# Graph attention block: w_heads times a_heads on VectorE, layer-2 score terms from the features, six LayerNorm passes on ScalarE

**Trace summary.** How to read it: one execution, slowest core, us unless ns; L and a number is a source line. 1 busy time by engine, 2 the same in 40 slices (tenths; PEclk the granted TensorE clock), 3 DMA queues, 4 the chain that set the end, 5 groups by cost and what they waited for, 6 DMA issues and landing times. The chain is left out here.

```text
span 139.2 us, 2705 instructions; the slowest of 8 cores (137.6 to 139.2 us)
## 1 busy us (share of the span) xinstructions
PE 124.8 (90%) x882; PEld 117.0 (84%) x882; DVE 107.7 (77%) x325; ACT 96.5 (69%) x236; POOL 75.4 (54%) x93
## 2 busy tenths in 40 slices
PE   6989999999999979999999998999899997995700
PEld 6689888889999959999999997999899987984700
DVE  6304889999999997999554979462999668999791
ACT  4106338999999998999999999699745566351000
POOL 4005606177886096393699595059934703436361
PEclk9965589999999999999999999999999999999985
DMA  3999596011020000000000000000000110011112
GB/s 95 220 283 325 155 347 242 2 32 46 0 75 5 0 0 0 5 2 0 2 5 2 0 0 0 5 0 0 0 5 0 38 38 2 5 38 38 38 38 75
DMA packets 3907, 7.52 MB, mean 54 GB/s; under 512 B 563, under 2 KB 1587, under 8 KB 3766
## 3 DMA queue, kind: packets, MB, share of 16 engines
q1 hardware_dynamic: 3748, 7.35, 16.3%
q10 hardware_dynamic: 146, 0.01, 0.1%
HBM read 6.31 MB, written 1.05 MB: 53 GB/s over the span
## 5 line engine op out<-in xcount | busy, mean ns | idle before, releaser
L319 POOL TENSOR_TENSOR att<-att,inv 128x512 f32<-128x512 f32 x16 | 17.0, 1067 | 16.1 <-DVE inv L903 16.1
L333 POOL TENSOR_TENSOR ht_lo<-elu_w,ht_hi 128x512 fp32r<-128x512 f32 x15 | 19.4, 1301 | 8.1 <-ACT ht_hi L581 8.1
L481 PE MATMUL bank<-wo_hi,ht_hi 128*128 128x260 f32 x64 | 19.0, 297 | 1.0 <-DVE f_sp L869 1.0
L393 PE MATMUL bank<-pt_hi,proj_hi 128*128 128x256 f32 x64 | 18.6, 291 | 0.7 <-issue 0.7
L481 PE MATMUL bank<-wo_lo,ht_hi 128*128 128x260 f32 x64 | 18.1, 283 | 0.0
L481 PE MATMUL bank<-wo_hi,ht_lo 128*128 128x260 f32 x64 | 18.0, 282 | 0.0
L393 PE MATMUL bank<-pt_lo,proj_hi 128*128 128x256 f32 x64 | 18.0, 282 | 0.0
L393 PE MATMUL bank<-pt_hi,proj_lo 128*128 128x256 f32 x64 | 18.0, 281 | 0.0
L636 ACT ACTIVATE att<-att,negmax 128x256 f32<-128x256 f32 x32 | 16.0, 506 | 0.0
L917 DVE SCALAR_TENSOR_TENSOR elu_w<-bank,elu_w 128x512 f32<-128x512 f32 x16 | 10.8, 680 | 4.5 <-ACT elu_w L662 4.4
L393 PE MATMUL bank<-wh_hi,xt_hi 128*128 128x512 f32 x32 | 13.5, 422 | 0.0
(11 more groups left out here) (142 smaller groups left out, 402.2 us busy)
## 6 DMA issues: line engine op xcount, KB each, us to landing
x_buf<-in_x_t SPq DMA_DIRECT2D x4, 256.0 KB, 8.9
raw_b<-in_w_heads_t SPq DMA_DIRECT2D x2, 512.0 KB, 6.9
raw_a<-in_w_heads SPq DMA_DIRECT2D x4, 256.0 KB, 8.1
raw_b<-in_w_out SPq DMA_DIRECT2D x1, 1024.0 KB, 6.6
x_buf<-in_x_rows SPq DMA_DIRECT2D x4, 256.0 KB, 4.6
out_y<-raw_a SPq DMA_DIRECT2D x8, 128.0 KB, 1.9
raw_a<-in_w SPq DMA_DIRECT2D x1, 512.0 KB, 7.0
elu_w<-in_adj SPq DMA_DIRECT2D x1, 256.0 KB, 8.4
```

What stands on the lines that cost most here:

```text
L319: nc.gpsimd.tensor_tensor(att[:, s, :, :], att[:, s, :, :], inv[:, s, :].unsqueeze(2).broadcast_to([P, NC, N]), ALU.mult).then_inc(probs_d ...
L333: nc.gpsimd.tensor_tensor(flat(ht[1][:, s, :, :]), elu_w[:, (i - 1) % ELU_SLOTS, :], flat(ht[0][:, s, :, :]), ALU.subtract).then_inc(h_lo_ ...
L393: mm = nc.tensor.matmul(ps, lhs(a, i), rhs(b, i), start=(start and i == 0 and j == 0), stop=(last_stop and i == n - 1 and j == 2))
L481: mm = nc.tensor.matmul(ps[:, 0:VN], ht[s][:, slot, oc, mc * P:(mc + 1) * P], wo[t][:, k, :], start=(k == 0 and j == 0), stop=(k == KC - 1 ...
```

**Old kernel.**

- time, median of 3 runs: 142.14 us (141.27 to 142.15)
- profiled execution: 141.03 us, span 139.2 us on its slowest core
- TensorE matmul, busy: 124.8 us (90%)
- VectorE, busy: 107.7 us (77%)
- ScalarE, busy: 96.5 us (69%)
- GpSimd, busy: 75.4 us (54%)
- read from HBM: 6.31 MB

**Task.**

```python
h = elu(gat_heads(x, adj, W_heads, a_heads))            # 4 heads, concatenated: [B, N, 1024]
out = elu(gat_heads(h, adj, W_out[None], a_out[None]))  # 1 head: [B, N, 256]
y = relu(out @ w1 + b1) @ w2 + b2 + out
x = layernorm(x + layernorm(y) * gamma + beta)

def gat_heads(x, adj, W, a):
    Wh = einsum('bnf,hfo->bhno', x, W)
    f1 = einsum('bhno,ho->bhn', Wh, a[:, :O])
    f2 = einsum('bhno,ho->bhn', Wh, a[:, O:])
    e = leaky(f1[:, :, :, None] + f2[:, :, None, :], 0.01)
    e = where(adj > 0, e, -1e9)
    return einsum('bhnm,bhmo->bhno', softmax(e), Wh)
```

**Modification.** The host no longer supplies the transposed copy. a_heads is laid out as a row, TensorE spreads it over all partitions with four products (`a_rows`), and VectorE forms w_heads times a_heads with 16 multiply-and-sum reductions (`u_heads`). In layer 2 the weights keep 256 columns, and VectorE forms f1 and f2 from the projected features and a_out with two reductions for each of the eight tiles (`f2_cols`); `u_out` and `out_cols` are gone. The mask, the bias rows and one more split of w_heads move from VectorE to GpSimd. In `ffn_out` the residual is added by two transposes of the unsplit fp32 tile instead of four products with an identity. The last LayerNorm pass of graphs 0 to 2 runs on ScalarE, with the shift -mean * rstd made on VectorE; graph 3's stays on VectorE. Ten fewer warm-up products are run. The orders of all engines and the bank table are new (shown in part).

```diff
-WARM_UP, WARM_UP_BANK = 24, 7
+WARM_UP, WARM_UP_BANK = 14, 7
...
+        f2pad = sb("f2pad", [P, 2, NC, P], F32)
-        wo = pair("wo", [P, KC, VN])
+        wo = pair("wo", [P, KC, O])
...
             load_x_t(0)
-            load_w_heads_t(0)
-            load_w_heads_t(1)
             for k in range(4):
...
-            sp.wait_ge(u_ready, 2)
+            sp.wait_ge(a_ready, H)
             sp.dma_start(raw_wo, w_out).then_inc(wo_loaded, 16)
-            sp.wait_ge(wh_lo_dve, 2)
-            sp.wait_ge(wh_lo_pool, 2)
+            sp.wait_ge(wh_lo_dve, 1)
+            sp.wait_ge(wh_lo_pool, 3)
+            sp.wait_ge(u_done, 4)
+            sp.dma_start(a_out_b[:, :], a_out.partition_broadcast(P)).then_inc(ao_loaded, 16)
...
+            def masks():
+                pool.wait_ge(adj_loaded, 16)
+                nc.gpsimd.tensor_scalar(flat(mask[:, :, :]), raw_adj, 0.0, MASKED, ALU.is_le,
+                                        ALU.mult).then_inc(masks_made, 1)
+
+            def bias_rows():
+
+                pool.wait_ge(b12_loaded, 16)
+                pool.wait_ge(rows_made, 1)
+                link(nc.gpsimd.tensor_copy(b12_hi, raw_b12), 7)
+                link(nc.gpsimd.tensor_scalar(b12_hi, b12_hi, row_w[0:2, 2:3], None, ALU.mult), 8)
+                nc.gpsimd.tensor_tensor(b12r[0:2, :], raw_b12, b12_hi, ALU.add).then_inc(bias_made, 1)
...
-            wheads_lo(2), wheads_lo(3), xt_lo(1), wout_lo(0), norm(0, 0), xt_lo(2), norm(0, 1), norm(0, 2), wout_lo(1)
+            wheads_lo(1), wheads_lo(2), wheads_lo(3), xt_lo(1), masks(), bias_rows(), xt_lo(2), norm(0, 0), norm(0, 1)
...
-            def u_heads(half):
-
-                ps = bank[BANK["u",]] if half else take("u")
-                pe.wait_ge(wh_t_loaded[half], 16)
-                if half == 0:
-                    pe.wait_ge(a_loaded, 16)
-                w_t = raw_b[:, :].rearrange("p (h c f) -> p h c f", h=H, c=OC)
-                for h in range(HALF * half, HALF * (half + 1)):
-                    for fc in range(FC):
-                        col = 2 * (H * fc + h)
-                        for oc in range(OC):
-                            mm = nc.tensor.matmul(ps[:, col:col + 2], w_t[:, h, oc, fc * P:(fc + 1) * P],
-                                                  a_heads_c[:, oc, h, :], start=(oc == 0), stop=(oc == OC - 1))
-                mm.then_inc(u_ready, 1)
+            def a_rows(q):
+
+                ps = take("a", q)
+                pe.wait_ge(a_loaded, 16)
+                nc.tensor.matmul(ps[:, :], ones_r[0:1, 0:P].bitcast(F32), a_heads_row[:, 2 * q * O:2 * (q + 1) * O],
+                                 start=True, stop=True).then_inc(a_ready, 1)
...
-                    pe.wait_ge(wh_lo_pool if half else wh_lo_dve, FC)
+                    pe.wait_ge(wh_lo_dve, 1)
+                    pe.wait_ge(wh_lo_pool, 3 if half else 1)
...
-                nc.tensor.matmul(ps[:, 0:O], ones_r[:, 0:P], b12r[:, O:2 * O], start=True, stop=False)
+                for oc in range(OC):
+                    nc.tensor.matmul(ps[:, oc * P:(oc + 1) * P],
+                                     elu_o[:, g % 2, oc * N + c * P:oc * N + (c + 1) * P], ident[:, :],
+                                     start=(oc == 0), stop=False, is_transpose=True)
+                nc.tensor.matmul(ps[:, 0:O], ones_r[:, 0:P], b12r[:, O:2 * O], start=False, stop=False)
                 split_product(ps[:, 0:O], lambda s, i: rt[s][:, g % FFN_SLOTS, i, rows],
-                              lambda s, i: w12s[s][:, 1, i, :], OC, start=False, last_stop=False)
-                for oc in range(OC):
-                    for s in range(2):
-                        mm = nc.tensor.matmul(ps[:, oc * P:(oc + 1) * P], ot[s][:, g % FFN_SLOTS, oc, rows],
-                                              ident_r[:, :], start=False, stop=(oc == OC - 1 and s == 1))
-                mm.then_inc(r_ready, 1)
+                              lambda s, i: w12s[s][:, 1, i, :], OC, start=False).then_inc(r_ready, 1)
...
-            out_rows(), u_heads(0), u_heads(1), project(0, 0), f_rows(0), project(0, 1), project(0, 2), project(0, 3)
-            scores(0, 0), scores(0, 1), f_rows(1), scores(0, 2), project(1, 0), scores(0, 3), project(1, 1)
...
+            a_rows(0), a_rows(1), a_rows(2), a_rows(3), project(0, 0), project(0, 1), project(0, 2), f_rows(0)
+            project(0, 3), f_rows(1), project(1, 0), scores(0, 0), scores(0, 1), scores(0, 2), project(1, 1)
...
-                act.wait_ge(po_done[mc], H * (g + 1))
-                if g == 0 and mc == 0:
-                    act.wait_ge(out_made, 1)
-                if g >= 2 and mc == 0:
-                    act.wait_ge(f2_ready, g - 1)
+                act.wait_ge(f2_sums_done, NC * g + mc + 1)
                 ps = bank[BANK["v", g, mc]]
                 copy(v[0][:, g % V_SLOTS, mc, :], ps[:, 0:O]).then_inc(v_hi_done, 1)
-                copy(f2pad[:, g % 2, mc, 0:FCOLS], ps[:, O:VN]).then_inc(f2_cols_done, 1)
...
+                    act.wait_ge(r_ready, NC * (g - 1))
...
+            def norm_out(g, c):
+                act.wait_ge(shift2_done, NC * g + c + 1)
+                nc.scalar.activation(ln[:, g % 2, c, :], ln[:, g % 2, c, :], ACT.Identity, scale=rs2[:, g, c:c + 1],
+                                     bias=shift2[:, g, c:c + 1]).then_inc(ln2_done, 1)
...
+            def u_heads(k):
+
+                half, c = k // FC, k % FC
+                dve.wait_ge(wh_loaded[k], 16)
+                dve.wait_ge(a_ready, HALF * (half + 1))
+                if k >= 2:
+                    dve.wait_ge(u_done, k - 1)
+                for h in range(HALF * half, HALF * (half + 1)):
+                    for j in range(2):
+                        ins = nc.vector.tensor_tensor_reduce(
+                            u_terms[:, 4 * (k % 2) + 2 * (h % HALF) + j, :], bank[BANK["a", h]][:, j * O:(j + 1) * O],
+                            raw_wh[:, c, h * O:(h + 1) * O], 1.0, 0.0, ALU.mult, ALU.add, u_sum[:, c, h, j:j + 1])
+                ins.then_inc(u_done, 1)
...
-            def u_out(k):
-
-                if k == 0:
-                    dve.wait_ge(wo_loaded, 16)
-                    dve.wait_ge(ao_ready, 1)
-                    dve.wait_ge(wh_lo_dve, 2)
-                    dve.wait_ge(wh_lo_pool, 2)
-                else:
-                    dve.wait_ge(uo_done, k)
-                for j in range(2):
-                    ins = nc.vector.tensor_tensor_reduce(uo_terms[:, j, :], bank[BANK["ao",]][:, j * O:(j + 1) * O],
-                                                         raw_wo[:, k, :], 1.0, 0.0, ALU.mult, ALU.add,
-                                                         uo_sum[:, k, j:j + 1])
-                ins.then_inc(uo_done, 1)
-
-            def out_cols():
-
-                dve.wait_ge(uo_done, KC)
-                hi, lo = (w[:, :, O:VN].rearrange("p k (j e) -> p k j e", e=2) for w in wo)
-                for e in range(2):
-                    ins = nc.vector.tensor_copy(hi[:, :, :, e], uo_sum[:, :, :])
-                ins.then_inc(uo_hi_done, 1)
-                dve.wait_ge(uo_hi_done, 1)
-                dve.wait_ge(wo_lo_done, 2)
-                nc.vector.memset(f2pad, 0.0)
-                for e in range(2):
-                    ins = nc.vector.tensor_tensor(lo[:, :, :, e], uo_sum[:, :, :], hi[:, :, :, e], ALU.subtract)
-                ins.then_inc(out_made, 1)
...
+            def f2_cols(g, mc):
+
+                n = NC * g + mc
+                dve.wait_ge(po_done[mc], H * (g + 1))
+                if n == 0:
+                    dve.wait_ge(ao_loaded, 16)
+                    dve.wait_ge(wh_lo_pool, 3)
+                else:
+                    dve.wait_ge(f2_cols_done, n)
+                if g >= 2 and mc == 0:
+                    dve.wait_ge(f2_ready, g - 1)
+                cols = f2pad[:, g % 2, mc, 0:FCOLS].rearrange("p (j e) -> p j e", e=2)
+                for j in range(2):
+                    ins = nc.vector.tensor_tensor_reduce(f2_terms[:, j, :], bank[BANK["v", g, mc]][:, 0:O],
+                                                         a_out_b[:, j * O:(j + 1) * O], 1.0, 0.0, ALU.mult, ALU.add,
+                                                         cols[:, j, 0:1])
+                ins.then_inc(f2_sums_done, 1)
+                dve.wait_ge(f2_sums_done, n + 1)
+                nc.vector.tensor_copy(cols[:, :, 1], cols[:, :, 0]).then_inc(f2_cols_done, 1)
...
+            def shift(g, c):
+                dve.wait_ge(rs2_done, NC * g + c + 1)
+                nc.vector.scalar_tensor_tensor(out=shift2[:, g, c:c + 1], in0=mv2[:, g, c, 0:1], scalar=-1.0,
+                                               in1=rs2[:, g, c:c + 1], op0=ALU.mult, op1=ALU.mult).then_inc(shift2_done, 1)
...
-            setup_dve(), xt_lo(0), wheads_lo(0), wheads_lo(1), masks(), u_split(), bias_rows(), project_lo(0, 0)
-            f_split(0), factors(0), project_lo(0, 1), u_out(0), project_lo(0, 2), u_out(1), logits(0, 0)
```

(73 more changed lines are left out.)

156 lines of the change are left out of this document (43 added, 113 removed), and 31 rows, old and new, of the table BANK.

**Estimate beforehand.** TensorE was taken to bound the middle, with ScalarE close behind. From 142.14 us, 4.2 off for the start, 1.5 off the end and 0.5 added in graph 3's chain gave 136.9 us, range 134.0 to 139.8.

**Outcome.** Run time went down by 3.4%.

| | before | after |
|---|---|---|
| median | 141.94 us (141.27 to 142.15) | 137.0 us (136.67 to 137.08) |
| ratio of the times | | 0.9655 (95% interval 0.9617 to 0.9693) |
| profiled span, slowest core | 139.2 us | 135.0 us |
| TensorE matmul, busy | 124.8 us | 120.8 us |
| VectorE, ScalarE, GpSimd, busy | 107.7, 96.5, 75.4 us | 110.4, 99.7, 82.2 us |

A forecast was written before the change was run, and what follows sets the result against it.

The forecast's parts named there:

- the start: Start of the kernel: without the 1 MB transposed load, weights come 3.2 us earlier, projecting starts near 9.6 us, saving 4.2 us.
- the layer-2 sums: Layer 2 on VectorE: 16 reductions lost, 16 others gained later, plus small copies; level in sum, about 0.5 us more in chain.
- the clock will probably still be at half speed there, as it was before, with the same cost: At the first projections, near 9.6 us: TensorE's clock still at half speed, costing the same as before.
- which has room: GpSimd: it has room to take over the mask and biases; no time was put on this.
- graph 3's chain: Last graph: VectorE's later layer-2 reductions and small copies add about 0.5 us to its chain.
- The residual's transposes and the six LayerNorm passes: End of the kernel: 16 transposes replace 32 identity products, six 432 ns passes leave VectorE; 1.5 us off.
- The strongest way to a slower kernel: VectorE's start reductions end at 15 us, scores start no earlier, second-layer reductions delay v, GpSimd's additions stall norms; about 144 us.

**Why the prediction came so near, and where its steps were wrong.**

The forecast was 136.9 us and 137.0 was measured, but the terms of the sum were not right one by one: the start brought less than forecast, the layer-2 sums cost more, and a shorter middle of the stream, which the sum did not hold, made up for both. That the total came within 0.1 us is luck.

The start was forecast to save 4.2 us, by a load of 1 MB less and a first projection at 9.6 us; it is worth 1.7. With the transposed load, TensorE's products, the 24 warm-up products and the old division of small work put back, the kernel took 138.73 us. The mechanism was right: without the 1 MB the splits that the first projection needs are ready at 7.5 to 9.8 us, and cores whose `a_rows` (the products that spread a_heads) were short begin to project at 8.3 to 9.6 us, as forecast or earlier. Two steps failed. The forecast put TensorE's own instructions ahead of the projections at nothing, and it held that "the clock will probably still be at half speed there, as it was before, with the same cost". The change puts eight one-row instructions of 512 columns there and takes ten warm-up products away. On cores 1, 2, 6 and 7 these eight take 7.19 us, on the others 3.8 to 4.1, and so the first projection waits for TensorE itself, until 11.71 us, only 1.0 to 2.1 us sooner than before (12.7 to 13.8 us, by core). Nor was the cost of the lower clock the same: on core 1 products start every 0.43 us from 11.71 to 17.42 us, 5.7 us long, against 4.4 on the slowest core before (13.78 to 18.2). With this, and one `f_rows` more ahead of it, the first transposition is only 1.0 us earlier. With 24 warm-up products in place of 14 no core had the long form (7.19 us), all spans came within 0.9 us, and the time was 136.2 us; so the new start without the cut in the warm-up is worth 2.5 us (138.73 to 136.2), of which the cut takes 0.8 back. The Trainium skill says in "TensorE: Matmul & The Clock Gate", section "What's actually happening", that "the default state is throttled, and activity releases the throttle"; the trace agrees: the 14 warm-up products, of 256 columns, start every 0.21 us on every core, and products of 256 columns in the middle every 0.12.

On cores 0, 3 and 5, which have the short form, a second thing took a part of the lead: the four factor products R on VectorE (scalings of a 128x256 tile that the scores need), 1.38 us before, took 3.96 us on core 3 and 2.33 on core 0, and TensorE waited 2.4 and 1.6 us for them. On core 3 its granted clock was then 0.66 from 21 to 26 us, and that core, first to project at 8.34 us, ended last, at 135.0. The mask and bias rows had moved to GpSimd, "which has room"; on core 3 the last of the bias rows and the split of x behind it were running then, on core 0 that split alone. With the bias rows moved behind another operation the factors of graph 0 took 1.38 us again and those of graph 1 took 2.72. So GpSimd had the time, but not without cost to VectorE. The Trainium skill's page "SBUF — State Buffer", section "Who interferes with whom", says that VectorE and GpSimd share a pair of ports as an exclusive lock, and that a tensor_scalar of VectorE can take it; the trace agrees, with one such instruction at 2660 ns against 406. But freeing the factors gave no time (138.18 us, 1.2 slower): six of the eight cores had the long `a_rows` in that run and no wait for the factors, and the rows now delayed GpSimd's first normalization, for which TensorE then waited 1.0 us.

The layer-2 sums were forecast as level work with 0.5 us more in graph 3's chain. Left out of the new kernel, they take 2.2 us off (134.78 us), about the sum of three waits (2.3 us) of TensorE before the transposition of the score columns; graphs 1 and 2 pay, too, not only graph 3. Left out of the old kernel they take about 0.5 us off (ratio 0.9963, 0.9912 to 1.0014). So this term was mis-sized at 0.5: the reductions moved from where TensorE hardly waited for VectorE to between two of its own steps, and cost 2.2 us there.

The forecast did not name the columns: products of 256 columns instead of 260, 192 of them, took 23.19 us instead of 24.22, 1.0 us of TensorE's own time. From one start to the next it is 117 ns instead of 120 in the median, which accounts for 0.6 of this; the rest lies at the ends of groups, and no run changed the columns alone. That part of the same change pays up to half of the 2.2.

The residual's transposes and the six LayerNorm passes were forecast at 1.5 us off the end. The size held: with the residual added by four products again the kernel took 138.18 us, so the two transposes are worth 1.2; with the six passes back on VectorE it took 137.55 us, 0.5 us by the medians and nothing by the ratios. The place did not: the gain lies in TensorE's stream ahead of the last product, and behind it the kernel takes 8.0 to 8.5 us instead of 7.6 to 7.7, though four of the old residual's products stood there.

The main cause of the measured 4.9 us is therefore a shorter stream of TensorE in the middle, and the earlier start only second. From the first transposition to the last product TensorE took 101.9 us before and 98.1 after, 3.7 us less: 2.0 for the residual, 1.0 for the layer-2 products, 0.6 less waiting, 0.2 for work that stands earlier now, less 0.2 that other groups took more. The first transposition came 1.0 us earlier (28.69 us on a core with the long `a_rows`, 29.64 on the slowest core before), and the tail behind the last product grew by 0.3. Together this is the 4.4 us between the spans of these two cores (134.8 and 139.2). The waiting is a balance: 2.3 us new for the layer-2 sums against about 2.9 gone elsewhere (ahead of the first layer-2 product 0.9, ahead of ffn_in 0.9, ahead of ffn_out 0.9, an issue gap of 0.7, less 0.5 new ahead of the layer-2 attention). The first of these did not come from the old reductions: with them left out of the old kernel it was still 0.9. That all of them went by the new orders of the engines is argued from the two lists of waits; no run changed the orders alone. The single runs leave as much open: the start (1.7 us), the residual (1.2) and the passes (up to 0.5), less what the reductions cost more in their new place (2.2 against 0.5), come to 1.7 us. With the 1.0 of the layer-2 products that is 2.7 of the 4.9. The other 2.2 us no run shows; by the waits they belong to the new orders and banks.

The strongest way to a slower kernel, reductions on VectorE that finish so late that scores start no earlier, did not come. They ended at 12.3 us on core 3, a microsecond ahead of the 13.3 of the forecast, and at 14.8 on core 1, behind the long `a_rows`; the scores started at 20.3 to 22.8 us against 22.19 on the slowest core before, so on the worst core no earlier. Yet five projections and two `f_rows` were done by then, and not four and one.

**What to carry to other kernels.**

- When a change takes warm-up products away or puts thin ones behind them, look at every core: TensorE may stay at its lower level on some (here four of eight, until 16.3 to 17.4 us), and the slowest sets the time. Read it from the intervals between like instructions, not from the clock column alone.
- Work given to an idle GpSimd is not free for VectorE: here a scaling of 128x256 in SBUF took 2660 ns beside it instead of 406. Look at what VectorE runs at that time, and at what GpSimd owes to others right behind it.
- Price a reduction by what stands between its producer and its consumer. Sixteen reductions of the same form cost about 0.5 us off the chain and 2.2 us on it; and a total that comes out right can hide two wrong terms.

**What the runs showed of the hardware that was not expected.**

- Eight fp32 instructions of one row by 512 columns took 3.82 to 4.09 us on four cores and 7.19 us on the other four, in one execution of one program, while the granted clock of the window read 1.00 on core 1. The Trainium skill warns in "TensorE: Matmul & The Clock Gate", section "Seeing it yourself", that clock events in a trace can be unreliable; this trace agrees.
- A VectorE tensor_scalar of 128x256 in SBUF took 2660 ns instead of 406 while GpSimd ran two operations of 1.27 and 1.25 us back to back. It ended at 20.3 us, behind both (20.1), and not between them. On single cores of three variants of the kernel one instruction ended behind each of the two operations instead, after 1440 and 1350 ns.
- By the starts of instructions, a 128x128 fp32 transposition occupied TensorE for 0.073 us (1.17 us for 16), the fp32r product of the same shape for 0.11 us (3.16 us for 28).
- A product of 260 columns cost 3 ns more than one of 256 in the median of the starts (120 and 117 ns) and 5 ns more in the sum of all 192 (24.22 and 23.19 us). By the 0.23 us of 512 columns, four columns would be 1.8 ns (an estimate).
